# Load order, first conditioning product and first query/key projection of a two-layer diffusion transformer, rearranged

## The diff under test

The second half of x is loaded ahead of the first weights. GpSimd no longer scales parts of `ada0`; it zeroes `k_diag` and `v_diag` at the start. VectorE takes the statistics of both halves and normalises both, and then multiplies each quarter of `ada0` and sums it in one instruction. ScalarE has no part in that sum, and rounds both pieces of the first query/key weights ahead of `h_out(0)`. TensorE turns the identity 18, 4 and 8 times around the two turns of x (`keep_warm`; 9 times between them before). The first queries and keys are projected into four banks, split half by half of the tokens, and in the second half the keys go first; the first scores wait for the first half of the queries only.

```diff
 FF_BANKS = [0, 1, 7, 6]
 CTX1_BANKS = [2, 3]
+FIRST_BANKS = {"q": (7, 4), "k": (6, 5)}
 V0_BANKS = [6, 4, 5, 6, 7, 6, 7, 6]
...
     out_stored = sem("out_stored")
     pool_setup = sem("pool_setup")
-    ada_0_scaled = {e: sem(f"ada_0_scaled_by_{e}") for e in ("dve", "pool")}
     ada_0_done, ada_scaled, ada_done = sem("ada_0_done"), sem("ada_scaled"), sem("ada_done")
...
             s.recip = sem(f"{name}_recip")
             s.probs = sem(f"{name}_probs")
+            if k == 0:
+                s.first_q_proj, s.first_k_proj = sem(f"{name}_first_q_proj"), sem(f"{name}_first_k_proj")
+                s.first_q_high, s.first_k_high = sem(f"{name}_first_q_high"), sem(f"{name}_first_k_high")
+                s.first_q, s.first_k = sem(f"{name}_first_q"), sem(f"{name}_first_k")
             s.probs_turned = sem(f"{name}_probs_turned")
...
         load_x(0)
+        load_x(1)
         for c in order:
...
                 sp.wait_ge(*order[c.index - SLOTS].done)
             sp.dma_start(c.raw, c.src).then_inc(staged[c.slot], 16)
-            if c.index == 0:
-                load_x(1)
         for t in range(HT):
...
                     do_high(name)
                 do_low(name)
-        def scale_ada_0(c):
-            pool.wait_ge(*chunks["ada0"].arrived)
-            pool.wait_ge(vectors_in, 16)
-            weights = ada_by_channel(0)[:, c, :]
-            pool.tensor_tensor(weights, weights, cond, ALU.mult).then_inc(ada_0_scaled["pool"], 1)
...
         pool.memset(eps[:, :], EPS).then_inc(pool_setup, 1)
         pool.memset(zero[:, :], 0.0).then_inc(pool_setup, 1)
-        pool.wait_ge(pool_setup, 3)
+        pool.memset(k_diag[:, :, :], 0.0).then_inc(pool_setup, 1)
+        pool.memset(v_diag[:, :, :], 0.0).then_inc(pool_setup, 1)
+        pool.wait_ge(pool_setup, 5)
         norm_std(0)
-        scale_ada_0(2)
-        scale_ada_0(3)
         norm_std(1)
         do_split("qk0_0a", "qk0_0b", "v0_0", "v0_1")
-        pool.memset(k_diag[:, :, :], 0.0).then_inc(pool_setup, 1)
-        pool.memset(v_diag[:, :, :], 0.0).then_inc(pool_setup, 1)
         do_split("qk0_1")
...
                 for j, (lo, hi) in enumerate(((0, 0), (0, 1), (1, 0))):
-                    if j == 1 and i == 0 and a == 0:
+                    if j == 1 and i == 0 and k == 0 and s == 0:
+                        pe.wait_ge(*((z.q, 1) if a else (z.first_q, 1)))
+                    elif j == 1 and i == 0 and a == 0:
                         pe.wait_ge(z.q, s + 1)
...
                         inner_ready(k, 2)
                         out_begin(k, 0, 2, (z.inner, 2))
+                    if k == 0 and g == 0:
+                        pe.wait_ge(z.first_q_high, 1)
+                    elif a == 0 or g == 1:
+                        pe.wait_ge(z.q_high, s + 1)
                     if a == 0:
-                        pe.wait_ge(z.q_high, s + 1)
                         pe.wait_ge(z.k_high, s + 1)
...
                     if k == 0 and g == 0:
                         pe.wait_ge(z.k, 1)
+                        pe.wait_ge(z.q, 1)
                         project_v(k, 0, V0_BANKS[0])
...
         pe.wait_ge(ident_in, 16)
+        keep_warm(18)
         norm_turn(0)
-        keep_warm(9)
+        keep_warm(4)
         norm_turn(1)
-        for half in range(2):
-            h_ready(half)
-            project(0, 0, 0, PROJ_BANK, tokens(half), half and sig[0].q_proj)
-            project(0, 0, 1, O_BANK, tokens(half), half and sig[0].k_proj)
+        keep_warm(8)
+        h_ready(0)
+        project(0, 0, 0, FIRST_BANKS["q"][0], tokens(0), sig[0].first_q_proj)
+        project(0, 0, 1, FIRST_BANKS["k"][0], tokens(0), sig[0].first_k_proj)
+        h_ready(1)
+        project(0, 0, 1, FIRST_BANKS["k"][1], tokens(1), sig[0].k_proj)
+        project(0, 0, 0, FIRST_BANKS["q"][1], tokens(1), sig[0].q_proj)
         self_attention(0)
...
                 act.activation(c.high, c.raw, ACT.Copy).then_inc(c.high_done[0], 1)
-        def sum_ada_0():
-            for by, c in (("dve", 0), ("dve", 1), ("pool", 2), ("pool", 3)):
-                weights = ada_by_channel(0)[:, c, :]
-                act.wait_ge(ada_0_scaled[by], c % 2 + 1)
-                act.activation(weights, weights, ACT.Copy, accum_out=ada_sums[:, 0, c:c + 1])\
-                    .then_inc(ada_0_done, 1)
         def h_out(m):
...
             act.wait_ge(pool_setup, 3)
             act.activation(unused[:, :], zero[:, :], function)
+        def first_high(n, half):
+            z, bank_of = sig[0], FIRST_BANKS["qk"[n]][half]
+            proj = (z.q_proj, z.k_proj) if half else (z.first_q_proj, z.first_k_proj)
+            to = (k_parts(0) if n else q_parts(0, N))[0][:, tokens(half)]
+            act.wait_ge(proj[n], 1)
+            ins = act.activation(to, bank[bank_of][:, tokens(half)], ACT.Copy,
+                                 scale=1.0 if n else SCALE)
+            if half:
+                ins.then_inc(z.k_high if n else z.q_high, 1)
+            else:
+                ins.then_inc(z.first_k_high if n else z.first_q_high, 1)
...
-        sum_ada_0()
-        do_round("qk0_0a")
+        do_round("qk0_0a", "qk0_0b")
         h_out(0)
         h_out(1)
-        do_round("qk0_0b")
-        q_high(0, 0, PROJ_BANK)
-        k_high(0, 0, O_BANK)
+        first_high(0, 0)
+        first_high(1, 0)
+        first_high(1, 1)
+        first_high(0, 1)
         self_attention(0)
...
                 .then_inc(h_dve, 1)
-        def scale_ada_0(c):
+        def sum_ada_0(c):
             dve.wait_ge(*chunks["ada0"].arrived)
             dve.wait_ge(vectors_in, 16)
             weights = ada_by_channel(0)[:, c, :]
-            dve.tensor_tensor(weights, weights, cond, ALU.mult).then_inc(ada_0_scaled["dve"], 1)
+            dve.scalar_tensor_tensor(out=weights, in0=weights, scalar=1.0, in1=cond, op0=ALU.mult,
+                                     op1=ALU.mult, accum_out=ada_sums[:, 0, c:c + 1])\
+                .then_inc(ada_0_done, 1)
...
             dve.wait_ge(z.k_high, s + 1)
             dve.tensor_tensor(low, src, high, ALU.subtract).then_inc(z.k, 1)
+        def first_low(n, half):
+            z, bank_of, at = sig[0], FIRST_BANKS["qk"[n]][half], tokens(half)
+            high, low = (t[:, at] for t in (k_parts(0) if n else q_parts(0, N)))
+            src = bank[bank_of][:, at]
+            if half:
+                dve.wait_ge(z.k_high if n else z.q_high, 1)
+            else:
+                dve.wait_ge(z.first_k_high if n else z.first_q_high, 1)
+            if n:
+                ins = dve.tensor_tensor(low, src, high, ALU.subtract)
+            else:
+                ins = dve.scalar_tensor_tensor(out=low, in0=src, scalar=SCALE, in1=high,
+                                               op0=ALU.mult, op1=ALU.subtract)
+            if half:
+                ins.then_inc(z.k if n else z.q, 1)
+            else:
+                ins.then_inc(z.first_k if n else z.first_q, 1)
...
-        for i in range(HT):
-            norm_stats(0, i)
-        scale_ada_0(0)
+        for m in range(2):
+            for i in range(HT):
+                norm_stats(m, i)
         norm_apply(0)
-        scale_ada_0(1)
-        for i in range(HT):
-            norm_stats(1, i)
+        norm_apply(1)
+        for c in range(4):
+            sum_ada_0(c)
         ada_out(0)
-        norm_apply(1)
         h_out(0)
         h_out(1)
-        q_low(0, 0, PROJ_BANK)
-        k_low(0, 0, O_BANK)
+        first_low(0, 0)
+        first_low(1, 0)
+        first_low(1, 1)
+        first_low(0, 1)
         self_attention(0)
```

## What the kernel has to compute

```python
def _ada_ln(x, t, W, b):
    emb = t @ W + b                       # t: (B, 1, 256), W: (256, 512)
    scale, shift = jnp.split(emb, 2, axis=-1)
    mu = x.mean(-1, keepdims=True)
    var = ((x - mu) ** 2).mean(-1, keepdims=True)
    xn = (x - mu) * jax.lax.rsqrt(var + EPS)
    return xn * (1.0 + scale) + shift
def _attn(x, ctx, Wq, Wk, Wv, Wo, bo, heads):
    q, k, v = heads of x @ Wq, ctx @ Wk, ctx @ Wv
    sim = jnp.einsum('bihd,bjhd->bhij', q, k) * scale
    attn = jax.nn.softmax(sim, axis=-1)
    out = jnp.einsum('bhij,bjhd->bihd', attn, v).reshape(b, n, -1)
    return out @ Wo + bo
...
h = _ada_ln(x, t, n1_w, n1_b)             # the change acts here
x = _attn(h, h, q1, k1, v1, o1_w, o1_b, H) + x
h = _ada_ln(x, t, n2_w, n2_b)
x = _attn(h, context, q2, k2, v2, o2_w, o2_b, H) + x
h = _ada_ln(x, t, n3_w, n3_b)
x = _ff(h, ff_w1, ff_b1, ff_w2, ff_b2) + x
# second block: the same order, with rotary positions and another feed-forward part
```

## The kernel as it stood

| | |
|---|---|
| median of 3 runs | 396.88 us (396.46 to 411.38) |
| the profiled execution's own time | 397.63 us |
| its span (slowest core) | 395.8 us; the 8 cores 393.9 to 395.8 us |
| PE busy | 364.5 us, 92% |
| DVE busy | 292.1 us, 74% |
| ACT busy | 238.0 us, 60% |
| POOL busy | 228.2 us, 58% |
| chain that ended last | PE 59%, DVE 18%, ACT 16%, issue 3%, DMA 2%, POOL 1% |
| granted TensorE clock, 0 to 30 us | 1.00 |

### Profiler output for the unedited kernel

How to read it: one execution, slowest core, us unless ns; L and a number is a source line. 1 busy time by engine, 2 the same in 40 slices (tenths; PEclk the granted TensorE clock), 3 DMA queues, 4 the chain that set the end, 5 groups by cost and what they waited for, 6 DMA issues and landing times.

```text
span 395.8 us, 7186 instructions; the slowest of 8 cores (393.9 to 395.8 us)
## 1 busy us (share of the span) xinstructions
PE 364.5 (92%) x2603; PEld 290.0 (73%) x2603; DVE 292.1 (74%) x617; ACT 238.0 (60%) x524; POOL 228.2 (58%) x332
## 2 busy tenths in 40 slices
PE   0899999999999989999999999979999989989987
PEld 0667666766566668898999998947767656888877
DVE  2768488787888995487763997796888985579572
ACT  1557676776768774358553615337888889333372
POOL 2599920030539994349850849775858872172760
PEclk9999999999999999999999999998999999999999
DMA  7832002013153212003300042410101112020000
GB/s 180 297 120 98 11 2 79 15 41 97 37 161 116 97 61 101 0 2 109 115 19 1 32 156 68 147 53 2 53 2 53 55 64 98 2 91 17 0 2 27
DMA packets 8834, 26.53 MB, mean 67 GB/s; under 512 B 1216, under 2 KB 2528, under 8 KB 8800
## 3 DMA queue, kind: packets, MB, share of 16 engines
q1 hardware_dynamic: 8512, 25.87, 20.3%
q10 hardware_dynamic: 288, 0.21, 0.3%
HBM read 25.82 MB, written 0.26 MB: 66 GB/s over the span
## 4 chain that ended last, share of the span: by engine, by line
PE 59%; DVE 18%; ACT 16%; issue 3%; DMA 2%; POOL 1%; ACTq 0%; DVEq 0%
PE bank L593 33%; ACT probs L1213 8%; PE bank L710 8%; PE bank L697 6%; PE bank L677 5%; ACT probs_t_or_rot L1220 4%; PE bank L951 2%; DMA cond_and_vec<-cond_and_vec_dram 2%; DVE probs L1676 2%; PE bank L922 1%; DVE qk_or_ff_low L1588 1%; DVE neg_max L1656 1%; DVE ada_sums L1496 1%; ACT probs L1227 1%; ACT qk_or_ff_high L1174 1%
## 5 line engine op out<-in xcount | busy, mean ns | idle before, releaser
L1213 ACT ACTIVATE probs<-bank,neg_max 128x512 f32<-128x512 f32 x96 | 65.6, 695 | 17.5 <-DVE neg_max L1656 17.5
L1656 DVE TENSOR_REDUCE neg_max<-bank 128x1 f32<-128x512 f32 x96 | 62.6, 680 | 8.0 <-PE bank L677 7.8
L697 PEld LDWEIGHTS bank<-ident,probs 128*128 128x128 f32 x384 | 41.1, 140 | 18.6 <-issue 12.4
L697 PE MATMUL bank<-ident,probs 128*128 128x128 f32 x384 | 53.2, 280 | 0.5 <-DVE probs_t_or_rot L1669 0.4
L710 PE MATMUL bank<-probs_t_or_rot,v_or_q 128*64 128x256 f32 x384 | 46.7, 385 | 0.3
L1220 ACT ACTIVATE probs_t_or_rot<-bank 128x512 f32<-128x512 f32 x72 | 39.7, 603 | 8.4 <-PE bank L697 8.4
L434 POOL TENSOR_TENSOR qk_or_ff_low<-stage,qk_or_ff_high 128x256 fp32r<-128x256 f32 x56 | 42.3, 787 | 3.1 <-ACT qk_or_ff_high L1132 2.7
L1676 DVE TENSOR_SCALAR probs<-probs,recips 128x512 f32<-128x512 f32 x64 | 42.8, 710 | 1.1
L593 PE MATMUL bank<-h_high,qk_or_ff_high 128*128 128x256 f32 (+1 forms) x150 | 38.0, 334 | 5.5 <-DVE qk_or_ff_low L1588 3.2
L710 PEld LDWEIGHTS bank<-probs_t_or_rot,v_or_q 128*64 128x64 f32 x384 | 26.4, 136 | 17.8 <-issue 7.5
L593 PE MATMUL bank<-h_low,qk_or_ff_high 128*128 128x256 f32 (+1 forms) x150 | 35.6, 319 | 2.1 <-DVE h_low L1479 2.0
(11 more groups left out here) (153 smaller groups left out, 885.6 us busy)
## 6 DMA issues: line engine op xcount, KB each, us to landing
stage<-w_out_dram SPq DMA_DIRECT2D x12, 512.0 KB, 3.4
stage<-w_qk_dram SPq DMA_DIRECT2D x7, 512.0 KB, 4.7
stage<-w_ff_dram SPq DMA_DIRECT2D x6, 512.0 KB, 3.3
stage<-ada_w_dram SPq DMA_DIRECT2D x5, 512.0 KB, 3.9
stage<-w_v_dram SPq DMA_DIRECT2D x4, 512.0 KB, 6.7
stage<-w_xq_dram SPq DMA_DIRECT2D x4, 512.0 KB, 3.9
stage<-ctx_k_dram SPq DMA_DIRECT2D x4, 384.0 KB, 3.8
stage<-ctx_v_dram SPq DMA_DIRECT2D x4, 384.0 KB, 5.5
```

What stands on the lines that cost most here:

```text
L697: ins = pe.transpose(bank[TURN_BANKS[i % 2]][:, jt * P:jt * P + P], probs[:, i, jt * P:jt * P + P], ident[:, :])
L1213: act.activation(probs[:, i, :], bank[SCORE_BANKS[i]][:, :], ACT.Exp, bias=neg_max[:, n % 8:n % 8 + 1], scale=1.0, accum_out=sums[:, n % 8 ...
L1656: dve.tensor_reduce(neg_max[:, n % 8:n % 8 + 1], bank[SCORE_BANKS[i]][:, :], AX.X, ALU.max, negate=True).then_inc(z.neg_max, 1)
```

## Timing with the edit

Change in run time: +0.76%.

The changed kernel takes 399.81 us (median of 6 runs, 398.78 to 401.09) against 396.89 us: a ratio of 1.0076, interval 1.0052 to 1.0100. It is slower by three quarters of a per cent, where 393.7 us was forecast. The profiled run took 401.09 us, the longest of the six. A few executions, of the kernel before as well, ran with a lower granted clock on one die and took up to 9% longer; the ratios, and all times and spans under the experiments, leave them out.

A forecast was written before the change was run, and what follows sets the result against it. TensorE's wait for its first operand before the first scores was taken as the bound. Scores 2.6 to 3 us sooner and up to 1 us less value-weight wait were summed to 3.2 off 396.9: 393.7 us, range 392.2 to 396.2.

The forecast's parts named there:

- The coefficients come near 11.9 us: Before the first projection: four fused VectorE products of 0.45 to 0.55 us end near 11.4, coefficients 11.9 against 12.7 before.
- VectorE is free when the conditioning weights arrive: Start-up: conditioning weights, queued behind 256 KB more of x, land at 9.3 us, and the four fused products follow.
- ScalarE's two roundings set the start of h at 12.6 us: Before the first projection: two roundings of 0.61 us each precede h's first half, which runs from 12.6 to 13.6 us.
- Both halves projected in 3.4 us: First query/key projections: 13.6 to 17.0 us, so first scores start near 17.0 instead of 19.64, 2.6 to 3 us sooner.
- The identity turns end near 13.4 us, and would cost if they ran past 15: TensorE's 30 warming and 8 real transposes end near 13.4; past 15 us, or with later weights, 398 us; no separate chance.
- GpSimd's earlier value weights give up to 1 us: Before the value projection: value weights split several us earlier, removing up to 1 us of wait near 24 us.
- The rest carries a shift to the end: After the start-up: the rest of the kernel is a chain that keeps a shift.
- One core's sum stands for the chip: Whole kernel: one timeline's start-up times were summed to 3.2 us off 396.9, with no separate figures by core.
- the expected 3 us: Start-up: first scores 2.6 to 3 us sooner; with the value-weight wait, 3.2 us off the whole kernel.

The follow-up runs named there:

- the pause: Changed kernel with GpSimd's splits waiting for the four sums, 20 identity turns for 8, and GpSimd pausing after its first query/key split until h's low parts: ratio 1.0040.

## Afterwards

### Why the prediction was wrong

**The main cause.** The change made VectorE and GpSimd work at the same time on data in SBUF, and they slow each other. VectorE now makes the first coefficients alone, by four fused sums (each multiplies a quarter of the conditioning weights and sums it in one instruction), and GpSimd's first weight splits fell on the same stretch. With nothing changed but a wait that holds these splits back until the four sums are made, the ratio to the kernel before fell from 1.0076 to 1.0024: two thirds of the loss. A fused sum took 0.42 us on cores where GpSimd was idle and 0.94 us beside its splits, in one and the same run, and 0.42 us on all eight cores with the wait. That is up to 2 us on the path to the first coefficients, and in the profiled run it struck the two cores that set the time. In the kernel before, ScalarE rounded the second piece of the query/key weights only after both halves of h, and GpSimd idled 2.72 us for it; in that gap VectorE made most of h undisturbed, at 0.42 us for a low part (h less its rounded part). The change moved both roundings ahead and closed the gap.

The Trainium skill, "SBUF — State Buffer", section "Who interferes with whom", says that a VectorE instruction with two SBUF inputs contends with a GpSimd instruction that reads SBUF. The trace agrees: the sums and the low parts of h, with two SBUF inputs, went from 0.42 us to between 0.72 and 0.99, and the scaling of h, which reads a PSUM bank, stayed at 0.53 to 0.57 us throughout. Work with one SBUF input was not spared here: VectorE's rounding of h went from 0.29 us to between 0.47 and 0.74.

Point by point:

- **The coefficients come near 11.9 us** (four fused sums of about 0.5 us each, ending at 11.4). Wrong, and the step that failed. Alone a sum took 0.42 us, less than assumed, and where nothing met them the coefficients' last instruction started at 10.86 to 12.35 us. Beside GpSimd a sum took 0.94, and that instruction started at 13.74 to 16.34. The prediction counted GpSimd's earlier start as a pure gain.
- **VectorE is free when the conditioning weights arrive** (taken as 9.3 us). Wrong on several cores. It takes statistics of both halves of x first, and it could begin the second half between 5.9 and 9.2 us, depending on the core; on the slowest core the sums could start only at 12.50 us, where the products of before had started at 8.78. Had they then taken as long as on an undisturbed core (1.58 us from the first sum to the last instruction of the coefficients), the latter would have started near 14.1 us, against 12.45 before and 16.34 measured. So on that core an estimated 1.6 of 3.9 us are the late x, and 2.3 the collision. With the old load order in the changed kernel, the second half of x came at 8.8 to 10.0 us on all cores and the ratio rose from 1.0076 to 1.0123: that wait is on the path.
- **ScalarE's two roundings set the start of h at 12.6 us.** Wrong: on the slowest core they ended at 12.23 us, and ScalarE then waited 4.36 us for the coefficients.
- **Both halves projected in 3.4 us.** Wrong: 5.5 to 6.4 us from the first projection to the first scores. Two terms were missing. The low parts of h took 0.72 to 0.95 us beside the splits, and TensorE waited 0.6 to 1 us for them in the first half; and it ran at 1.2 GHz for part or all of the stretch (0.63 us for a pair of matmuls, not 0.40), having idled ahead of the projection or during it. With GpSimd held back until all of h was split, and 12 more turns of the identity through TensorE, which keep it busy, it took 3.2 to 3.6 us, which is the forecast.
- **The identity turns end near 13.4 us, and would cost if they ran past 15.** Eight turns took 1.91 us on the slowest core, the 0.24 us each that was assumed, but 1.04 us on six cores, and the turns ended at 10.7 to 13.7 us on seven of them. On the slowest they ended at 15.25 us, but the coefficients came later still. So they held nothing up; on most cores they ended 1.8 us or more ahead of the projection. By themselves 12 more of them gave no time back (ratio 1.0076), since the slowest core still waited for VectorE. The weights were no later than forecast either: ScalarE began to round the first query/key weights at 9.0 to 11.0 us, not 11.3.
- **GpSimd's earlier value weights give up to 1 us.** Right, and a little more: from the first scores to the first value projection passed 3.4 us on six cores, where 4.6 us had passed on six before.
- **The rest carries a shift to the end.** Right: from the first value projection to the end, 370.4 to 371.6 us before and 370.8 to 371.8 after, on every core.
- **One core's sum stands for the chip.** Wrong. Four cores' first projections came earlier, by up to 1.7 us, and four later, by up to 2.7. Over all runs the mean core went from 394.7 to 395.3 us, the slowest from 395.7 to 397.7, so 1.4 us of the rise is spread between the cores. (These runs of before were 0.6 us slower than those beside the changed kernel.)

**Where the expected 3 us went.** With the splits held back behind the sums and 12 more identity turns, the kernel is level with the one before within its interval (ratio 1.0003, 0.9976 to 1.0030), not faster. With GpSimd held back further, until VectorE had made all of h, the first scores started at 16.4 to 18.0 us, as forecast, but then TensorE waited 2.14 us for the value weights and the ratio was 1.0040. GpSimd needs 1.42 + 1.44 + 2.33 + 2.78 = 8.0 us of splits before the value projection, and of the 2.99 us in which it was kept quiet for VectorE most came back as a wait for it. In the orders that were run, the start-up was bounded by two engines that do not do this work side by side at full speed.

What stays open: how much of the remaining 0.24% the lower clock costs alone, as the intervals with and without the longer turns overlap (1.0015 to 1.0034 and 0.9976 to 1.0030); and how much of it is the wait for the second half of x, as no run has VectorE make its sums ahead of that half's statistics.

### What to carry to other kernels

When work is moved earlier on GpSimd, look at what VectorE does in that stretch: elementwise work from SBUF there should be priced at up to twice its time (0.42 us became 0.72 to 0.95 here, a rounding of 0.29 became 0.47 to 0.74), and an idle stretch of GpSimd beside a critical VectorE chain is worth keeping. On several cores forecast the slowest one: put down for each core when each input lands, and ask whether a new order turns a difference in arrival into a collision on some of them. If an engine's idle stretch is filled to keep its clock, the filling has to last until the awaited operand is there on the latest core.

### What the runs showed of the hardware

- A fused product and sum (SCALAR_TENSOR_TENSOR with an accumulator, 128x256 f32, both inputs in SBUF) took 0.42 us plus a read of the accumulator of 0.08, one every 0.34 to 0.35 us; the plain product of before took 0.41 to 0.43. The Trainium skill, "Vector Engine (DVE) Microarchitecture Reference", section "Points that are easy to get wrong", says that this form with two non-bf16 SBUF sources halves throughput. The runs differ: alone it was no slower than the plain product, it took 0.94 us only beside GpSimd, and the measurement decides.
- Both sides pay, VectorE more: GpSimd's low parts of the first weights took 1.42 us for two with the pause, 0.71 each, and up to 3.36 us for four beside VectorE's sums, 0.84 each.
- The granted clock in the records said 1.00 on core 0 of the changed kernel from 16 to 24 us, while pairs of matmuls took 0.63 us there as on cores recorded at 0.50. The time of a matmul is the better witness. The Trainium skill, "TensorE: Matmul & The Clock Gate", section "Seeing it yourself", warns that these records can be unreliable, and the trace agrees.
- VectorE could begin the second half of x, the second transfer in its queue, between 5.87 and 9.20 us on the eight cores of one run, though every core issues the two halves' transfers in the same 0.94 us, from 0.74 us on.
